# Where VectorE forms its share of the query-key products in a pipelined transformer layer

## The edit

VectorE's share of the products becomes a function. From iteration 4 on it is called at the head of the iteration, before the sums of tile i-2; in iterations 0 to 3 it stays behind the row updates, where it was.

```diff
+            def share_products(i):
+                Z = tile(i, 1)
+                if Z is not None and pool_heads(i) < H:
+                    hp = pool_heads(i)
+                    n = H - hp
+                    dve.wait_ge(q_copied, Z + 1)
+                    wait(dve, qk_dve, shares(Z))
+                    dve.tensor_copy(q_share(i)[:, 0:n * DH], q_sb[:, Z % QR, hp * DH:D]).then_inc(q_shared, 1)
+                    dve.wait_ge(kv_copied, Z + 1)
+                    wait(dve, logits_ready, Z - 1)
+                    dve.wait_ge(q_shared, shares(Z + 1))
+                    dve.tensor_tensor(products(Z, hp, H), heads(q_share(i)[:, 0:n * DH], hp, H), keys(Z, hp, H), ALU.mult
+                                      ).then_inc(qk_dve, 1)
...
             for i in range(LASTS):
-                R_, V, A, Z = tile(i, 2), tile(i, 3), tile(i, 5), tile(i, 1)
+                R_, V, A = tile(i, 2), tile(i, 3), tile(i, 5)
+                if i >= 4:
+                    share_products(i)
                 if R_ is not None:
...
-                if Z is not None and pool_heads(i) < H:
-                    hp = pool_heads(i)
...
-                    dve.tensor_tensor(products(Z, hp, H), heads(q_share(i)[:, 0:n * DH], hp, H), keys(Z, hp, H), ALU.mult
-                                      ).then_inc(qk_dve, 1)
+                if i < 4:
+                    share_products(i)
                 if i == 2:
                     prepare_rest()
```

## What the kernel has to compute

```python
q = (x @ Wq + bq).reshape(B, T, 16, 16)
k, v = split((x @ Wdown + bdown) @ Wup + bup)          # 16 heads of 16 each
att = softmax(einsum('bthd,btgd->bthg', q, k) / sqrt(16))
x = layernorm(x + einsum('bthg,btgd->bthd', att, v).reshape(B, T, 256) @ Wout + bout)
scores = x @ w_router                                  # per sequence: the best 512 of 1024 tokens
top, idx = top_k(scores, 512)
h = gelu(x[idx] @ W1 + b1) @ W2 + b2
x = layernorm(x.at[idx].add(sigmoid(top) * h))
```

## Where the time went without the edit

| | before |
|---|---|
| time, median of 3 runs | 843.0 us (842.88 to 845.68) |
| the profiled execution: its time, its span | 846.0 us, 844.2 us |
| TensorE matmul busy | 753.2 us (89%) |
| VectorE busy | 737.7 us (87%) |
| GpSimd busy | 690.9 us (82%) |
| ScalarE busy | 630.5 us (75%) |

### One profiled run, no edit

The page is one execution under the profiler, slowest core; times in us unless marked ns, Lnnn a source line. Parts: engine busy times, 40 slices in busy tenths (PEclk is TensorE's granted clock), DMA queues, the critical chain, the costliest instruction groups (busy, mean ns, idle before and its releaser), DMA issues. The chain is left out here.

```text
span 844.2 us, 15177 instructions
## 1 busy us (share of the span) xinstructions
PE 753.2 (89%) x4547; PEld 597.8 (71%) x4547; DVE 737.7 (87%) x741; ACT 630.5 (75%) x2909; POOL 690.9 (82%) x359
## 2 busy tenths in 40 slices
PE   6787877887999999999999999999999999988893
PEld 3566767776668876788667867787768866874652
DVE  7999999999999999999999999999999999971000
ACT  2688877776888799868987799878987699665241
POOL 3679888899988999999999999999999999835313
PEclk9899998988999999999999999999999999999997
DMA  5000000012001111111011111111011200021100
GB/s 170 21 14 28 25 20 25 27 37 64 13 26 39 36 55 39 45 39 45 32 45 39 37 47 38 39 39 58 26 41 36 69 21 26 17 61 51 57 7 31
DMA packets 30329, 33.46 MB, mean 40 GB/s; under 512 B 4850, under 2 KB 27488, under 8 KB 30248
## 3 DMA queue, kind: packets, MB, share of 16 engines
q1 hardware_dynamic: 24874, 23.22, 9.0%
q0 software_dynamic: 4608, 8.48, 2.9%
q10 hardware_dynamic: 766, 0.79, 0.3%
HBM read 15.61 MB, written 21.10 MB: 43 GB/s over the span
## 5 line engine op out<-in xcount | busy, mean ns | idle before, releaser
L706 POOL TENSOR_TENSOR qk_prod<-q_sb,kv_sb 128x3840 f32<-128x3840 f32 (+3 forms) x64 | 505.7, 7902 | 24.1 <-ACT kv_sb L559 23.0
L532 ACT ACTIVATE expo<-logits,neg_max 128x16 f32<-128x16 f32 x1024 | 299.4, 297 | 36.3 <-DVE neg_max L860 35.7
L426 PE MATMUL psO<-ident,pv_prod 128*128 128x128 f32 x2048 | 259.1, 288 | 36.6 <-DVE pv_prod L877 36.5
L857 DVE TENSOR_REDUCE logits<-qk_prod 128x256 f32<-128x4096 f32 x64 | 282.6, 4416 | 7.9 <-issue 4.5
L877 DVE TENSOR_TENSOR pv_prod<-psD,kv_sb 128x2048 f32<-128x2048 f32 x128 | 287.3, 2286 | 2.2
L426 PEld LDWEIGHTS psO<-ident,pv_prod 128*128 128x128 f32 x2048 | 243.8, 149 | 50.8 <-issue 44.8
L532 ACT ACTIVATION_READ_ACCUMULATOR expo<-logits,neg_max 128x1 f32 x1024 | 195.6, 191 | 0.0
L416 PE MATMUL psF<-w_sb,hidT 128*128 128x256 f32 x512 | 117.1, 383 | 0.0
L403 PE MATMUL psF<-chosenT,w_sb 128*128 128x512 f32 x256 | 115.8, 598 | 1.3 <-ACT hidT L497 1.3
L416 PEld LDWEIGHTS psF<-w_sb,hidT 128*128 128x128 f32 x512 | 96.0, 192 | 15.3
L736 POOL DMA_INDIRECT chosen_dram<-row_sb,route x64 | 65.0, 1016 | 26.0 <-issue 12.3
(11 more groups left out here) (120 smaller groups left out, 848.4 us busy)
## 6 DMA issues: line engine op xcount, KB each, us to landing
xT_sb<-xT SPq DMA_DIRECT2D x64, 128.0 KB, 2.1
out<-out_sb SPq DMA_DIRECT2D x64, 128.0 KB, 2.0
chosen_x<-chosen_dram SPq DMA_DIRECT2D x32, 130.0 KB, 2.3
w_sb<-W SPq DMA_DIRECT2D x2, 1024.0 KB, 6.8
chosen_dram<-row_sb,route POOLq DMA_INDIRECT x64, 2.4
out<-plus_sb,target POOLq DMA_INDIRECT x32, 2.5
wq_sb<-Wq ACTq DMA_DIRECT2D x1, 257.0 KB, 3.4
wout_sb<-Wout ACTq DMA_DIRECT2D x1, 256.0 KB, 4.8
```

The costliest lines, as they stand in the source:

```text
L426: mm = pe.matmul(psO[:, a * P:(a + 1) * P], pv_prod[:, g * D + a * P:g * D + (a + 1) * P], ident[:], start=(g == 0 and a == 0), stop=(g == ...
L532: e = nc.scalar.activation(expo[:, u, h * H:(h + 1) * H], logits[:, u, h * H:(h + 1) * H], ACT.Exp, bias=neg_max[:, u, h:h + 1], accum_out ...
L706: pool.tensor_tensor(products(T, 0, hp), heads(q_sb[:, T % QR, 0:hp * DH], 0, hp), keys(T, 0, hp), ALU.mult).then_inc(qk_pool, 1)
L857: dve.tensor_reduce(logits[:, R_ % 2, :], qk_prod[:, R_ % 2, :].rearrange("p (n d) -> p n d", d=DH), AX.X, ALU.add).then_inc(logits_ready, 1)
```

## On the chip

The edit cost 0.82% of the run time.

The changed kernel takes 851.46 us, the median of 5 runs (851.13 to 852.28), beside 844.95 us for 5 runs of the kernel before (842.88 to 846.6): 1.0082 times as long, 95% interval 1.0061 to 1.0103. The change costs about 6.5 us. TensorE's mean granted clock in the profiled executions was 0.975 after and 0.964 before, so a lower clock is not the reason.

What follows compares the result with a forecast made beforehand. VectorE was taken to bound the stretch. Six two-head products at a net loss of 0.3 us each made about 2 us, against a base of 843 us; the forecast was no change, 844.5 us, range 838.5 to 850.

Steps and rivals of the forecast that it cites:

- what each late-key product loses: Six two-head products put ahead of VectorE's reduction: net loss 0 to 0.6 us each, mean 0.3, about 2 us in all.
- VectorE bounds the stretch: Where the change acts, VectorE sets the time: one tile's reduction takes 4416 ns, and all 64 idled only 7.9 us beforehand.
- only idle time can change: The change removes and adds no work; 30 small products just move ahead of the reduction, some ten microseconds earlier.
- the gain from filled gaps: VectorE's copy and product, 0.65 us together, fill its waits for GpSimd, once per eight-tile batch: up to 4 us.
- the keys come 1.3 us too late: Iteration 40's two-head product, moved ahead, cannot start before ScalarE's key copy ends at 443.92: 1.3 us of VectorE idling.
- the loss in the next batch: The next batch's reduction began at 535.83 after waiting anyway, so the loss there was estimated at 0 to 0.5 us.
- The prediction's own way to end slower: The whole 1.3 us is lost in every batch with nothing given back: 843 + 6 x 1.3 = 851 us.

## Review

### Why the prediction was wrong

The forecast was no change, 844.5 us in a range of 838.5 to 850, with a chance of 0.28 for slower. It took 851.46 us. The step that failed is the size of one term: what each late-key product loses. It was put at 0.3 us net on the mean, and it measured 2.4 to 2.8 us of waiting and 0.7 to 1.5 us left at the end of each batch.

**The main cause.** In six iterations, one in every eight from 24 to 64, VectorE forms its widest share of the products (two or three heads; nearly all other shares are narrow, one head). The change puts these ahead of VectorE's reduction, its sums of an earlier tile's products, at a time when ScalarE has not yet copied the keys of that tile. VectorE then stands for 2.4 to 2.8 us each time (15.6 us in all by the list of waits) with a ready reduction behind it. With these six products reading the keys of the tile before, which were already there, in the same order, the kernel took 843.78 us. With only these six put back it took 846.87 us, and with only these six moved 848.62 us; the kernel before took 845.86 us beside these three.

**Right: VectorE bounds the stretch, and only idle time can change.** From 490 to 536 us VectorE was busy for 44.7 of 46 us in the kernel before. Over the whole run the busy time of VectorE is 737.7 us before and 736.4 us after, and GpSimd's 690.9 and 690.7 us. Only idle time moved. But ScalarE, busy for 41.8 us of that stretch, has little room too, and it is ScalarE that carries the delay on, as shown below.

**Right in kind, half in size: the gain from filled gaps.** The reductions' idle time fell from 7.9 to 2.3 us in the changed kernel, and to 5.3 us where the six products read old keys. That kernel ran 2.1 us faster than before, half of the 4 us that was estimated.

**Right in kind, wrong in size: the keys come 1.3 us too late.** The prediction took from the timeline before that the wide product of iteration 40, put ahead of its reduction, would idle for 1.3 us until its keys were copied. The place was right, but the wait there measured 2.40 us. The estimate kept the times at which VectorE and the keys arrive in the kernel before, and both move. VectorE comes 0.65 us earlier, as the narrow product that used to stand just ahead has itself moved away. And the keys come 0.62 us later against VectorE: their copy began at 446.31 instead of 443.34, 2.97 us later, while the reduction of iteration 39 began only 433.87 - 431.52 = 2.35 us later. Less 0.19 us for the copy of the queries, 1.29 + 0.65 + 0.62 - 0.19 = 2.37 us.

**Wrong: the loss in the next batch, put at 0 to 0.5 us, and the mean of 0.3 us for each of the six.** That the reduction of the next batch (iteration 48) began after waiting anyway was taken as slack, without looking at its keys. In the kernel before ScalarE copied them like this:

```profile
536.65 0.58 ACT L559 ACTIVATE kv_sb<-psKV 128x512 f32<-128x512 f32 x1
```

They were there at 537.23, 1.40 us after that reduction, so the case was no better than the first. In the changed kernel VectorE waits 2.81 us in that iteration:

```profile
541.40 0.69 DVE L786 TENSOR_TENSOR qk_prod<-psD,kv_sb 128x512 f32<-128x512 f32 x1 [2.81 <-ACT kv_sb L559]
542.00 4.41 DVE L873 TENSOR_REDUCE logits<-qk_prod 128x256 f32<-128x4096 f32 x1
```

What was left of it at the end of each batch is read by setting the starts of the same reduction side by side (us later than in the kernel before, from the timelines; "moved, old keys" is the kernel with all products moved and the six reading keys that were there):

| iteration | 20 | 28 | 36 | 44 | 52 | 60 | 65 |
|---|---|---|---|---|---|---|---|
| the change | -0.4 | 0.9 | 2.4 | 3.5 | 4.8 | 5.4 | 6.5 |
| six put back | 0.1 | 0.5 | 0.8 | 1.2 | 1.3 | 0.8 | 0.8 |
| only the six moved | -0.3 | 0.9 | 1.8 | 2.3 | 3.0 | 3.1 | 3.5 |
| moved, old keys | 0.2 | -0.5 | -0.8 | -0.8 | -1.5 | -2.0 | -1.9 |

The change loses 0.7 to 1.5 us a batch, 6.9 us in six, where 0.3 us had been put down. (The prediction counted six two-head products. The first of these, in iteration 16, found its keys there; the sixth wait, in iteration 64, is that of a three-head product.) The last column is not yet the time of the kernel: from that reduction to the end the profiled executions took 108.1 us before, and 106.7, 109.2, 104.6 and 107.8 us in the order of the table. The one with only the six moved is the shortest run of its kernel, 846.05 us, and won its 3.5 us back in that last part; why the part varies was not tried.

**Why most of it is not given back.** VectorE regains 0.65 us at the end of each run of shares: the shift is 4.14 us in iteration 43 (482.81 against 478.67, the rows below) and 3.49 us in iteration 44 (494.19 against 490.70). ScalarE does not.

```profile
478.67 4.41 DVE L857 TENSOR_REDUCE logits<-qk_prod 128x256 f32<-128x4096 f32 x1
```

```profile
482.81 4.41 DVE L873 TENSOR_REDUCE logits<-qk_prod 128x256 f32<-128x4096 f32 x1
```

ScalarE last waits for VectorE's maxima in iteration 43:

```profile
487.71 0.31 ACT L532 ACTIVATE expo<-logits,neg_max 128x16 f32<-128x16 f32 x1 [2.63 <-DVE neg_max L876]
```

After that its own work carries the time through the iterations with the hidden layer, without another wait for VectorE and with none of more than 0.63 us for TensorE, up to the next late keys:

```profile
540.79 0.57 ACT L559 ACTIVATE kv_sb<-psKV 128x512 f32<-128x512 f32 x1
```

They come 540.79 - 536.65 = 4.14 us later than before, to the hundredth the shift of iteration 43. The other batches agree within 0.1 us: the late keys of iterations 32, 40, 56 and 64 come 1.49, 2.97, 5.40 and 6.08 us later, the reductions of iterations 27, 35, 51 and 59 start 1.58, 2.99, 5.41 and 6.09 us later. So each batch hands its delay to the next through ScalarE's keys, and the next adds its own. Before the change VectorE's reduction hung on these keys only through GpSimd's product, which in iteration 40 began 3.2 us after they were there:

```profile
447.13 7.79 POOL L706 TENSOR_TENSOR qk_prod<-q_sb,kv_sb 128x3584 f32<-128x3584 f32 x1
```

This reading rests on the timelines; a kernel with the keys copied earlier in ScalarE's own order was not tried.

**The prediction's own way to end slower, 851 us, was met by luck.** It was priced at 1.3 us for each of the six with nothing given back, added to 843 us, and it lay outside the stated range. The wait was about twice as long, more than half of it was given back within the batch, and the kernel before measured 844.95 us over five runs instead of 843.0 over three. The sum was met by errors that cancel.

**Why the parts do not add up.** The 24 other products alone cost 1.0 us, the six alone 2.8 us, both together 6.5 us (5.6 us against the later runs of the kernel before). With the narrow ones in place, VectorE reaches the wait 0.65 us earlier, and each share of the next iteration, moved ahead too, is one more product before the reductions up to iteration 43, from whose maxima ScalarE goes on. That is read from the timelines, and no run takes it apart further. Only without the wait is moving all 30 a gain.

### What to carry to other kernels

Work that is put ahead on an engine with one queue takes its waits along: before moving it, set the row that produces each of its inputs beside the place where it is to stand, in every phase of the schedule and not only in one. Here the six of 30 whose keys were late turned a gain of 2.1 us into a loss of 6.5 us. Leaving just these six behind was no remedy: it still took 1.0 us longer than the kernel before, so a mixed order has to be measured too. And when such a delay is priced, ask what the delayed engine's consumers will deliver later in turn, since the producer of the awaited input may hang on the very engine that waits for it.

### What the runs showed of the hardware that was not expected

GpSimd's product of one size has two durations, 1.0 us apart, and which one an iteration gets is the same in all five kernels: the 128x3840 product took 7.34, 7.33, 7.35, 7.33 and 7.33 us in iteration 41, and 8.34, 8.33, 8.32, 8.31 and 8.34 us in iteration 42. In iteration 41 it began 2.5 to 3.8 us after VectorE's reduction, a different time in each kernel, and kept its duration. So the moving of VectorE's work doesn't decide it here. What does was not tried.
